# A graph layer: node table in three products a block, and one one-hot of each group moved to ScalarE

## What was changed

- The table's seven products a block become three: a part that is common to the three thirds of the columns, the 32 columns left over, and the vectors' part. The two products that added x by the identity are gone; GpSimd adds x later from the copied table tile. ScalarE copies all 512 columns in one instruction, to four buffers in place of two.
- Blocks are spread one to a list from the fifth list on, and the last three blocks follow the last list. The stores of h and of its vectors go out at block 12 in place of 17.
- In the second stage ScalarE makes the one-hot of the first tile of each group as relu(1 - |number - node|), in two instructions, and VectorE that of the second tile.

```diff
-        tab = eb("tab", [B, 2, ZH])
+        TABS = 4
+        tab = eb("tab", [B, TABS, 512])
...
+        LATE = 3
...
-            return [b for b in range(NB) if 4 + b * (NL - 6) // NB == i]
+            return [b for b in range(NB - LATE) if 4 + b * (NL - 4) // (NB - LATE) == i]
+
+        def added_after(i):
+
+            return [b - 1 for b in turned_after(i - 2) if b > 0]
...
-                    if b == 17:
+                    if b == 12:
...
+                def add_x(b):
+
+                    pool.wait_ge(s["tab_copied"], b + 1)
+                    pool.tensor_tensor(hx_sb[:, b, 0:M0].rearrange("p (i f) -> p i f", i=2),
+                                       hx_sb[:, b, 0:M0].rearrange("p (i f) -> p i f", i=2),
+                                       tab[:, b % TABS, 2 * D:512].rearrange("p (i f) -> p i f", f=M1)[:, 1:6:4, :],
+                                       ALU.add).then_inc(s["x_added"], 1)
+                    pool.tensor_tensor(hx_sb[:, b, M0:D].rearrange("p (u k) -> p u k", k=3),
+                                       hx_sb[:, b, M0:D].rearrange("p (u k) -> p u k", k=3),
+                                       tab[:, b % TABS, 2 * D + M0:3 * D].rearrange("p (k u) -> p u k", k=3),
+                                       ALU.add).then_inc(s["x_added"], 1)
...
+                    for b in added_after(i):
+                        add_x(b)
+                for b in range(NB - LATE - 1, NB):
+                    add_x(b)
...
-                    if b >= 2:
-                        act.wait_ge(tab_stored[slot], 32 * (b // 2))
-                    act.activation(tab[:, slot, :], psTab[0:B, slot, 0:ZH], ACT.Copy).then_inc(s["tab_copied"], 1)
-                    act.activation(hx_sb[:, b, 0:M0], psTab[0:B, slot, ZH:ZH + M0], ACT.Copy).then_inc(s["x_added"], 1)
-                    act.activation(hx_sb[:, b, M0:D].rearrange("p (u k) -> p u k", k=3),
-                                   psTab[0:B, slot, ZH + M0:512].rearrange("p (k u) -> p u k", k=3), ACT.Copy
-                                   ).then_inc(s["x_added"], 1)
+                    if b >= TABS:
+                        act.wait_ge(tab_stored[b % TABS], 32 * (b // TABS))
+                        act.wait_ge(s["x_added"], 2 * (b - TABS) + 2)
+                    act.activation(tab[:, b % TABS, :], psTab[0:B, slot, :], ACT.Copy).then_inc(s["tab_copied"], 1)
...
                 stage_list(NL - 1)
+                for b in range(NB - LATE, NB):
+                    copy_table(b - 1)
+                    copy_turned(b)
                 copy_table(NB - 1)
...
                     if b >= 2:
-                        pe.wait_ge(s["x_added"], 2 * b - 2)
+                        pe.wait_ge(s["tab_copied"], b - 1)
                     h0, h1, to = hT[:, slot, :], h1T[:, slot, :], psTab[0:B, slot, :]
-                    pe.matmul(to[:, 0:2 * D].rearrange("p (i f) -> p i f", i=2)[:, :, 0:M0], h0,
-                              U0[:, 0:2 * M0].rearrange("p (i f) -> p i f", i=2), start=True, stop=True)
-                    pe.matmul(to[:, 0:2 * D].rearrange("p (i f) -> p i f", i=2)[:, :, M0:D], h1,
-                              U1[:, 0:2 * V].rearrange("p (i f) -> p i f", i=2), start=True, stop=True)
-                    pe.matmul(to[:, 2 * D:ZH], h0, U0[:, 2 * M0:2 * M0 + M1], start=True, stop=True)
-                    pe.matmul(to[:, ZH:ZH + M0], h0, U0[:, 2 * M0 + M1:], start=True, stop=False)
-                    pe.matmul(to[:, ZH:ZH + M0], ident[0:B, 0:B], hx_sb[:, b, 0:M0], start=False, stop=True)
-                    pe.matmul(to[:, ZH + M0:512], h1, U1[:, 2 * V:], start=True, stop=False)
-                    pe.matmul(to[:, ZH + M0:512].rearrange("p (k u) -> p k u", k=3), ident[0:B, 0:B],
-                              hx_sb[:, b, M0:D].rearrange("p (u k) -> p k u", k=3), start=False, stop=True
-                              ).then_inc(s["tab_ready"], 1)
+                    thirds = to[:, 0:3 * D].rearrange("p (i f) -> p i f", i=3)
+                    pe.matmul(thirds[:, :, 0:M0], h0, U0[:, 0:3 * M0].rearrange("p (i f) -> p i f", i=3),
+                              start=True, stop=True)
+                    pe.matmul(to[:, 3 * D:512], h0, U0[:, 3 * M0:], start=True, stop=True)
+                    pe.matmul(thirds[:, :, M0:D], h1, U1[:, :].rearrange("p (i f) -> p i f", i=3),
+                              start=True, stop=True).then_inc(s["tab_ready"], 1)
...
                 turn_list(NL - 1)
+                for b in range(NB - LATE, NB):
+                    multiply_block(b - 1)
+                    turn_block(b)
                 multiply_block(NB - 1)
...
+                    act.wait_ge(recs_loaded[load_of(g)], 16)
+                    if turn > 0:
+                        act.wait_ge(q["G_part_ready"], g - NSLOT + 1)
+                    act.activation(O[:, slot, 0, :], nodes[:, :], ACT.Abs, bias=rec_all[:, g * GT, 0:1],
+                                   scale=-1.0).then_inc(q["distances"], 1)
+                    act.wait_ge(q["distances"], g + 1)
+                    act.activation(O[:, slot, 0, :], O[:, slot, 0, :], ACT.Relu, bias=one[:, 0:1], scale=-1.0
+                                   ).then_inc(q["one_hots"], 1)
                     act.wait_ge(gathered[slot], 16 * GT * (turn + 1))
...
-                    pe.wait_ge(q["one_hots"], GT * (g + 1))
+                    pe.wait_ge(q["one_hots"], g + 1)
+                    pe.wait_ge(q["second_one_hots"], g + 1)
...
-                    for j in range(GT):
-                        dve.tensor_scalar(O[:, slot, j, :], nodes[:, :], rec_all[:, g * GT + j, 0:1], None, ALU.is_equal
-                                          ).then_inc(q["one_hots"], 1)
+                    dve.tensor_scalar(O[:, slot, 1, :], nodes[:, :], rec_all[:, g * GT + 1, 0:1], None, ALU.is_equal
+                                      ).then_inc(q["second_one_hots"], 1)
```

More of the change, by code:

```diff
@@ L188, in gnn_layer @@
         psTab = early.enter_context(nc.psum_tensor("psTab", [P, 2, 512], f32))
-        tab_stored = [sem(f"tab_stored{i}") for i in range(2)]
+        tab_stored = [sem(f"tab_stored{i}") for i in range(TABS)]
         n_small = []
@@ L272, in _ @@
                     for r0, r1 in SPLITS:
-                        sp.dma_start(tv[r0:r1, b, 0:ZH], tab[r0:r1, slot, :]).then_inc(tab_stored[slot], 16)
-                    if b == 17:
+                        sp.dma_start(tv[r0:r1, b, 0:ZH], tab[r0:r1, b % TABS, 0:ZH]).then_inc(tab_stored[b % TABS], 16)
+                    if b == 12:
                         sp.wait_ge(s["h_ready"], 2 * NB)
@@ L279, in _ @@
                 sp.wait_ge(s["h_stored"], 64)
+                for i in range(TABS):
+                    sp.wait_ge(tab_stored[i], 32 * ((NB + TABS - 1 - i) // TABS))
                 for i in range(2):
-                    sp.wait_ge(tab_stored[i], 32 * ((NB + 1 - i) // 2))
                     sp.wait_ge(h0T_stored[i], 16 * ((NB + 1 - i) // 2))
@@ L694, in gnn_layer @@
         nodes = sums.enter_context(nc.sbuf_tensor("node_numbers", [P, 2 * B], f32))
+        one = sums.enter_context(nc.sbuf_tensor("one", [P, 1], f32))
         gp = sums.enter_context(nc.psum_tensor("G_part", [P, NPART, 512], f32))
         q = {n: sem(n) for n in (
-            "numbers_made", "G_zeroed", "G_added", "one_hots", "products", "edge_products", "G_part_ready",
+            "numbers_made", "G_zeroed", "G_added", "one_hots", "products", "distances", "edge_products", "second_one_hots", "G_part_ready",
             "rv_step", "indices_made", "weights_loaded", "weights_scaled")}
@@ L747, in _ @@
                           allow_small_or_imprecise_dtypes=True).then_inc(q["numbers_made"], 1)
+                pool.memset(one[:, :], 1.0).then_inc(q["numbers_made"], 1)
                 for g in range(NG):
@@ L770, in _ @@
                 make_indices(1)
+                act.wait_ge(q["numbers_made"], 2)
                 for g in range(NG):
@@ L775, in _ @@
                             make_indices(c)
+                    act.wait_ge(recs_loaded[load_of(g)], 16)
[6 more added lines that the diff above has]
+                                   ).then_inc(q["one_hots"], 1)
                     act.wait_ge(gathered[slot], 16 * GT * (turn + 1))
                     for j in range(GT):
-                        t = g * GT + j
                         act.activation(Z[:, slot, j, ZB:ZS], Z[:, slot, j, ZB:ZS], ACT.Copy,
-                                       scale=rec_all[:, t, 5:6]).then_inc(q["edge_products"], 1)
+                                       scale=rec_all[:, g * GT + j, 5:6]).then_inc(q["edge_products"], 1)
                     if g == 100:
```

## What the kernel has to compute

```python
h = jnp.maximum(_layernorm(x, axis=-1), 0.0)
xj0, xj1 = _split(h[dst])                        # gather by edge
m0, m1 = _tp(xj0, xj1, dist, r_vec, wm000, wm011, wm101, wm110)
d0, d1 = _lin(xj0, xj1, lm0, lm1)
agg = jax.ops.segment_sum(_merge(m0 + d0, m1 + d1), src, num_segments=N)
a0, a1 = _split(agg)
x0, x1 = _split(h)
u0, u1 = _tp(x0, x1, a0, a1, wu000, wu011, wu101, wu110)
ud0, ud1 = _lin(x0, x1, lu0, lu1)
return x + h + _merge(u0 + ud0, u1 + ud1)
```

## Where the time went without the edit

| | before |
|---|---|
| time, median of 3 runs | 1257.95 us |
| time of the profiled execution | 1256.57 us |
| its span | 1254.8 us |
| TensorE busy, 0 to 200 us | 135.94 us |
| TensorE / VectorE / ScalarE / GpSimd busy, 650 to 864 us | 185.41 / 181.00 / 59.70 / 148.61 us |
| TensorE / VectorE / ScalarE / GpSimd busy, 864 to 1254 us | 374.23 / 365.84 / 299.55 / 354.52 us |
| granted TensorE clock, mean | 0.946 |

### Its profile

The page is one execution under the profiler, slowest core; times in us unless marked ns, Lnnn a source line. Parts: engine busy times, 40 slices in busy tenths (PEclk is TensorE's granted clock), DMA queues, the critical chain, the costliest instruction groups (busy, mean ns, idle before and its releaser), DMA issues. The chain is left out here.

```text
span 1254.8 us, 24360 instructions
## 1 busy us (share of the span) xinstructions
PE 1066.5 (85%) x7738; PEld 906.5 (72%) x7738; DVE 1033.3 (82%) x1889; ACT 530.1 (42%) x1772; POOL 870.7 (69%) x703
## 2 busy tenths in 40 slices
PE   0269998928889889898888988989899999999998
PEld 0268887928788888788888878888566666666665
DVE  8986464238888888888888888887699999999998
ACT  1014431212222222223242222221788888888884
POOL 2044444457666766677676676663899999999996
PEclk9979898969999999999999999989899999999999
DMA  6001115189755655656565565553333433334430
GB/s 148 0 8 47 41 42 135 34 127 249 215 164 161 179 162 163 174 155 172 160 178 160 163 180 161 161 161 102 70 82 89 97 82 78 78 82 95 92 80 9
DMA packets 96177, 148.53 MB, mean 118 GB/s; under 512 B 54281, under 2 KB 71876, under 8 KB 96092
## 3 DMA queue, kind: packets, MB, share of 16 engines
q0 software_dynamic: 29440, 100.86, 29.2%
q1 hardware_dynamic: 66652, 46.62, 17.3%
HBM read 134.42 MB, written 13.01 MB: 117 GB/s over the span
## 5 line engine op out<-in xcount | busy, mean ns | idle before, releaser
L805 PE MATMUL G_part<-Z,O 128*125 128x192 f32 x1736 | 473.6, 356 | 101.9 <-DVE G L843 76.8
L755 POOL DMA_INDIRECT Z<-table,idx x434 | 420.9, 970 | 180.7 <-issue 114.4
L805 PEld LDWEIGHTS G_part<-Z,O 128*125 128x125 f32 x1736 | 271.3, 197 | 119.3 <-issue 113.3
L779 ACT ACTIVATE Z<-Z,rec_all 128x160 f32<-128x160 f32 x434 | 162.1, 420 | 431.7 <-DMA Z<-table,idx 431.6
L806 PEld LDWEIGHTS G_part<-Z,O 128*125 128x125 f32 x1736 | 319.3, 196 | 0.0
L806 PE MATMUL G_part<-Z,O 128*125 128x96 f32 x1736 | 319.1, 267 | 0.0
L958 ACT ACTIVATE pairs<-agg,hs 125x64 f32<-125x64 f32 x784 | 201.7, 337 | 0.0
L823 DVE TENSOR_SCALAR O<-node_numbers,rec_all 128x250 f32<-128x250 f32 x434 | 137.8, 359 | 65.3 <-issue 51.8
L1123 POOL TENSOR_TENSOR q<-hs,agg 125x1024 f32<-125x1024 f32 x75 | 142.3, 1926 | 23.4 <-ACT agg L946 21.4
L450 PE MATMUL list_sums<-work 121*96 121x128 f32 x832 | 109.5, 297 | 39.2 <-DVE work L628 39.2
L450 PEld LDWEIGHTS list_sums<-work 121*96 121x96 f32 x832 | 106.6, 183 | 40.4 <-issue 28.3
(11 more groups left out here) (173 smaller groups left out, 1438.7 us busy)
## 6 DMA issues: line engine op xcount, KB each, us to landing
hb<-h0t_dram SPq DMA_DIRECT2D x50, 500.0 KB, 6.1
Z<-table,idx POOLq DMA_INDIRECT x434, 3.5
table<-tab SPq DMA_DIRECT2D x25, 154.0 KB
hx_sb<-in_x SPq DMA_DIRECT2D x1, 1750.0 KB
h_dram<-h_sb SPq DMA_DIRECT2D x1, 1750.0 KB
hs<-h_dram SPq DMA_DIRECT2D x25, 70.0 KB
out<-res SPq DMA_DIRECT2D x25, 70.0 KB
rec_dram<-zeros SPq DMA_DIRECT2D x1, 1302.0 KB, 7.5
```

The costliest lines, as they stand in the source:

```text
L755: pool.indirect_dma_start(Z[:, slot, j, 0:TW], None, table, bass.IndirectOffsetOnAxis(ap=idx[:, t:t + 1], axis=0)).then_inc(gathered[slot] ...
L779: act.activation(Z[:, slot, j, ZB:ZS], Z[:, slot, j, ZB:ZS], ACT.Copy, scale=rec_all[:, t, 5:6]).then_inc(q["edge_products"], 1)
L805: pe.matmul(to, of, Z[:, slot, j, 0:GW], start=j == 0, stop=False)
```

## Measured

The kernel now needs 6.2% less time.

The changed kernel takes 1178.49 us, the median of 4 runs (1176.71 to 1181.17), against 1257.3 us for the kernel before, the median of 4 runs beside it (1254.82 to 1258.6). The ratio is 0.9377, with a 95% interval from 0.9354 to 0.9401, so the change saves 78.8 us. The forecast was 1193 us with a range from 1175 to 1218 us.

A forecast was written before the change was run, and what follows sets the result against it. VectorE was taken to bound the summing of the edges, and TensorE the making of the lists and table. The sum was 1258 - 48 - 17 = 1193 us, 8 times in 10 between 1175 and 1218 us.

The forecast's parts named there:

- VectorE was the limit of the summing stage, and GpSimd became it: Summing of the edges: VectorE sets the pace at 2.77 us a group; GpSimd at 2.51 and TensorE stand right behind.
- The size of that term, 48 us: Summing of the edges, 217 groups: 2.55 us a group expected in place of 2.77, saving 48 us.
- ScalarE has room: Summing of the edges: two more ScalarE instructions at 0.5 us each, about 2.1 us a group in all, still fit.
- The way to a slower kernel: Summing of the edges: ScalarE's dependent one-hot pair becomes the limit at 2.95 us a group, 1280 us; chance of slower 0.05.
- The first stage, 17 us: Making of lists and table, TensorE the limit: shorter products and three blocks moved behind the lists save 17 us.
- 0.8 us of shorter products for each of 22 blocks: Table blocks between lists: three products need 1.5 us where seven took about 2.3, saving about 0.8 us a block.
- three blocks of 3.5 us that leave the lists: Lists stage: three further blocks, 3.5 us each with their turning and its wait, leave the lists and come behind them.
- 8 us that come back behind the lists: Behind the last list: about 8 us of latency come back from the three late blocks, partly under the last scatters.
- The update stage is untouched: Update stage after 880 us: claimed untouched by the change, with no term in the sum.

The follow-up runs named there:

- the table part alone: Kernel before with the changed kernel's first stage, both one-hots of a group staying with VectorE; 1219.54 us against 1256.78 us, ratio 0.9692.
- the one-hots alone: Kernel before with the one-hot of each group's first tile made by ScalarE, first stage untouched; 1216.25 us, ratio 0.9652.

## Looking back

### Why the prediction was right, and where its terms were off

**The measured outcome.** The change took the kernel from 1257.3 to 1178.5 us by two nearly independent gains. Moving one of the two one-hots from VectorE, which set the pace while the edges were summed, to ScalarE, which had room, saved 40.5 us when it was done alone. Shortening TensorE's table products and spreading the blocks evenly between the lists saved 37.2 us when it was done alone. The forecast of 1193 us was right in direction and held in its range, but the saving was 79 us where 65 us were forecast: the first stage gave 41.5 us in the traces against a forecast 17, the summing stage 40.6 against 48, and the third stage, whose code is the same, was 4.1 us longer. That the number held has some luck in it: with the first stage's error alone the time would have been 1193 - 24.5 = 1168.5 us, below the range of 1175 to 1218, and the two other errors, 11.5 us together, made up for half of it.

**VectorE was the limit of the summing stage, and GpSimd became it: right.** The forecast said that VectorE sets the pace before the change and that GpSimd and TensorE stand right behind. With the one-hot moved alone, the stage fell from 621.4 us to 580.9 us. In the changed kernel GpSimd's gathers follow each other with no more than 0.30 us between them from 320 to 760 us. With VectorE's remaining one-hot left out as well, some 50 us of its work, the stage fell by only 7.2 us. With half of the gathers left out it fell by 20.1 us, and GpSimd then waited 302 us for TensorE.

**The size of that term, 48 us: too large by 7 us, from two errors that partly cancel.** The forecast took 2.55 us a group in place of 2.77, from gathers started every 1.25 us. After the change they start every 1.305 us on the mean (1.382 before), 2.61 us a group. The 0.06 us more are 13 us over 217 groups. A row of one typical gather, 0.95 us busy and 0.30 us between two, was read where the mean over the stage was needed: the mean gather took 0.970 us before the change, which with 0.30 us gives 2.54 us a group, and after it 0.995 us, which no row of before could show. Most gathers take 0.95 us, and some up to 1.29 us after the change. Against these 13 us stand 7 us that the forecast did not count: behind the last gather the stage had 20.4 us to go before and 13.3 us after. The Trainium skill, in Perfetto Trace Analysis under GPSIMD Engine Instruction, says to time GpSimd instructions "by the start-to-start spacing of consecutive instructions" rather than by the reported duration; the trace here agrees that the duration is not the whole cost, with 1.305 us from start to start beside a mean duration of 0.995 us.

**ScalarE has room: right.** The estimate was 0.5 us for each new instruction, and they took 0.489 and 0.504 us; with its two own products that is 1.83 us a group by the means, against a forecast 2.1 with its waits, and ScalarE stood idle for 199 us waiting for gathered rows. The Trainium skill, in VectorE: DVE Perf Modes under the TRN2 errata for SBUF sources, gives 224 cycles plus one for each element at 1.2 GHz for ScalarE, an estimate of 0.395 us for 250 elements; the measured 0.489 and 0.504 us are longer, and the measurement decides. The row names no operand read for each partition, which both instructions have. The way to a slower kernel, in which ScalarE's pair depends on itself and sets 2.95 us a group, did not come: ScalarE was idle before the pair's second instruction for 7.1 us in all 217 groups.

**The first stage, 17 us: too small by more than half.** The forecast had three terms: 0.8 us of shorter products for each of 22 blocks, 17.6 us; three blocks of 3.5 us that leave the lists, 10.5 us; and 8 us that come back behind the lists. By themselves they come to 20 us and not to 17. The same three terms in the traces are 19.5, 29.3 and 7.4 us back, 41.4 us together. So the term of the blocks that leave the lists was the one that failed.

- The three products were estimated at 1.5 us from overlapping durations. From the first to the transposes behind them it is 1.24 us, against 2.29 us for the seven before, so the normal list became 1.05 us shorter (6.18 to 5.13 us) and not 0.8. Over the lists that is 19.5 us in the traces.
- The even spread was counted as three blocks that leave and mostly come back. What it really removed were five lists with two blocks. There TensorE turned a block and waited for ScalarE's copy of it, 0.90 us on three of the five, and behind each of these waits slow products followed, at once or in the next list. On the list at 143 us the clock was 0.54 on the mean from 150.5 to 158 us, and 5.44 us were lost. Another of the five met the large store of h, and its step took 16.3 us in place of 6.18. These lists and what followed them cost 37.4 us over the normal step before. After the change 8.1 us over the normal step are left, nearly all at the store, and 7.4 us came back behind the lists.

Two runs tried the spread. With the old spread put back in the changed kernel, which also let the store of h, at the thirteenth block, fall on a doubled list, the time was 1191.45 us, 13.0 us more. With the new spread and the earlier store alone in the kernel before it was 1243.47 us, 12.7 us less. Neither isolates the spread, and part of its gain is luck of position: in the first of these runs TensorE stood for 11.5 us at the store, where it stands for 5.0 us with the new spread, and that one step holds 8 of the 13.0 us.

The other 24.5 us of the first stage's 37.2 belong to the shorter products with the four table buffers and the addition on GpSimd. How they divide was not tried. The length of the products on TensorE, 1.05 us in each of 21 steps, about 22 us, would account for most of them. The late blocks behind the lists also gained: with seven products each took 5.15 to 5.36 us there, at a mean clock of 0.53, and with three 2.40 to 3.22 us.

**The update stage is untouched: right for its code, not for its time.** It took 376.9 us against 372.8 us. The same stage took 372.4 us with the table part alone and 377.2 us with the one-hots alone, but 372.4 us when only VectorE's one-hot was left out of the changed kernel, and 373.0 us when the old spread of the blocks was put back in it. So neither part of the change by itself fixes its length. TensorE's granted clock in it was 0.98 before and 0.96 after; what sets it is open.

### What to carry to other kernels

When work of one engine is threaded between steps of a longer chain, look at the uneven steps and not only at the normal one: a second item behind one step that needs another engine's answer costs its own work and a wait, and here often a stretch at the lower clock behind the wait. List the starts of the repeated step over the whole stage, subtract the normal step, and price the rest separately. And when an engine is relieved, price the next limit by its mean from start to start over the stage; here GpSimd's gathers at 1.305 us took back part of what VectorE's relief had offered, and with the gathers halved only 20 us more were to be had before TensorE and the turn of VectorE's loop stopped it.

### What the runs showed of the hardware that was not expected

- TensorE's granted clock fell toward its 1.2 GHz level behind waits as short as 0.90 us (at 150.5 us in the kernel before, 0.54 on the mean over the next 7.5 us). But the same wait of 0.90 us at 120.52 us in the same kernel, and one of 1.06 us in another run, were followed at once by products at the full 2.4 GHz (0.59 us for 192 columns in both). What tells them apart is open.
- The same third stage took either 372.4 to 373.0 us (five kernels) or 376.7 to 377.2 us (three kernels), and two kernels that differ only by VectorE's one-hot in the stage before fell on different sides. Each is one profiled execution. A difference of 4 to 5 us in total time can come from there.
- A gather's time on GpSimd is not constant: in the kernel after most took 0.94 to 0.95 us, and a few up to 1.29 us. Their mean fell from 995 to 974 ns when VectorE had less to do, and to 972 ns when half of the gathers were left out; before the change it was 970 ns. What lengthens them was not isolated.
- VectorE's turn of its loop every eight groups, in which its code reads the next eight places, still leaves it idle for 2.33 to 2.8 us. TensorE's waits for VectorE's add into G (63.2 us in the stage) lie mostly right behind these turns: of 16.0 us from 560 to 700 us, 14.0 did.
